# A new order of the stages in all five programs of a two-layer gated transformer kernel

**Trace summary.** How to read it: one execution, slowest core, us unless ns; L and a number is a source line. 1 busy time by engine, 2 the same in 40 slices (tenths; PEclk the granted TensorE clock), 3 DMA queues, 4 the chain that set the end, 5 groups by cost and what they waited for, 6 DMA issues and landing times.

```text
span 155.0 us, 5009 instructions; the slowest of 8 cores (150.3 to 155.0 us)
## 1 busy us (share of the span) xinstructions
PE 137.3 (89%) x1964; PEld 102.2 (66%) x1964; DVE 122.4 (79%) x278; ACT 113.5 (73%) x218; POOL 90.3 (58%) x161
## 2 busy tenths in 40 slices
PE   0939779998899899999999998776899999999993
PEld 0216435755435375677978886565788998989982
DVE  5498679989989999799987679687956999895421
ACT  3355999899998786885889897893687768555910
POOL 0477043993477676848708569684504758484950
PEclk9995999999999999999999999998589999999999
DMA  4999999999999000000848000000000000010010
GB/s 81 249 261 314 303 279 322 259 416 294 270 282 304 27 4 0 4 0 6 311 118 324 0 4 0 4 0 6 4 0 0 4 2 4 3 37 34 0 38 34
DMA packets 6807, 17.84 MB, mean 115 GB/s; under 512 B 1832, under 2 KB 3368, under 8 KB 6016
## 3 DMA queue, kind: packets, MB, share of 16 engines
q1 hardware_dynamic: 6784, 17.52, 37.8%
HBM read 16.99 MB, written 0.52 MB: 113 GB/s over the span
## 4 chain that ended last, share of the span: by engine, by line
PE 69%; DVE 15%; ACT 7%; issue 4%; DMA 3%; SPq 1%; DVEq 0%; ACTq 0%
PE bank L1506 9%; PE bank L1463 8%; PE bank L1291 7%; PE bank L1229 5%; PE bank L1404 4%; DMA xs<-in_x 3%; PE bank L1088 3%; DVE w1T L1891 3%; DVE arena L1664 3%; PE bank L1256 2%; PE bank L1392 2%; PE bank L1340 2%; PE bank L1133 2%; PE bank L1069 2%; ACT arena L823 2%
## 5 line engine op out<-in xcount | busy, mean ns | idle before, releaser
L212 POOL TENSOR_TENSOR arena<-arena,half 128x1 f32<-128x1 f32 x16 | 10.1, 628 | 18.6 <-DVE arena L201 18.6
L1463 PE MATMUL bank<-arena,w1T 128*128 128x128 f16 x264 | 17.7, 227 | 0.8 <-DVE arena L1802 0.8
L1463 PEld LDWEIGHTS bank<-arena,w1T 128*128 128x128 f16 x264 | 16.2, 102 | 1.0 <-issue 1.0
L1506 PE MATMUL bank<-w2T,arena 128*128 128x256 f16 x132 | 15.1, 273 | 0.0
L1506 PEld LDWEIGHTS bank<-w2T,arena 128*128 128x128 f16 x132 | 12.9, 98 | 1.5
L980 ACT ACTIVATE arena<-bank,late 128x128 f32<-128x128 f32 x44 | 12.6, 369 | 1.5 <-PE bank L1463 1.5
L1664 DVE TENSOR_REDUCE arena<-bank 128x8 f32<-128x512 f32 x16 | 10.8, 686 | 3.8 <-PE bank L1133 3.7
L708 POOL TENSOR_TENSOR arena<-arena 128x512 f16<-128x512 f32 (+1 forms) x12 | 12.0, 1020 | 2.7 <-ACT arena L992 2.6
L1056 PE MATMUL bank<-wA 128*128 128x512 f16 x26 | 9.8, 494 | 3.9 <-DVE wA L1568 3.9
L229 ACT ACTIVATE arena<-xs,arena 128x256 f32<-128x256 f32 x16 | 9.6, 601 | 4.6 <-POOL arena L214 4.4
L724 POOL TENSOR_TENSOR arena<-arena 128x512 f16<-128x512 f32 x8 | 11.1, 1395 | 3.2 <-ACT arena L926 3.1
(11 more groups left out here) (213 smaller groups left out, 378.1 us busy)
## 6 DMA issues: line engine op xcount, KB each, us to landing
arena<-in_w SPq DMA_DIRECT2D x3, 1024.0 KB, 11.9
arena<-in_Wq SPq DMA_DIRECT2D x3, 512.0 KB, 9.0
arena<-in_Wo SPq DMA_DIRECT2D x3, 512.0 KB, 10.4
arena<-in_w1T SPq DMA_DIRECT2D x1, 1408.0 KB, 6.8
arena<-in_w2T SPq DMA_DIRECT2D x1, 1408.0 KB, 6.7
halves<-in_halves SPq DMA_DIRECT2D x1, 1280.0 KB, 14.3
arena<-in_Cq SPq DMA_DIRECT2D x3, 384.0 KB, 8.4
arena<-in_Dq SPq DMA_DIRECT2D x3, 192.0 KB, 7.9
```

What stands on the lines that cost most here:

```text
L212: g.tensor_tensor(ln.rs[:, p, :], ln.ve[:, p, :], half[:, :], ALU.pow).then_inc(ln.rstd, 1)
L1463: last = pe.matmul(bank[HID4[(p + c) % 2]][:, (j - j0) * P:(j - j0 + 1) * P], w1T[:, wp, k, j * P:(j + 1) * P], xT4[:, p, xp, k, :], start ...
L1506: last = pe.matmul(bank[OUT4[t]][:, 0:D], hs[:, p, hp, j * P:(j + 1) * P], w2T[:, wp, j, :], start=False, stop=(j == EB - 1 and n == 2))
```

**Timings so far.**

| | before |
|---|---|
| time, median of 3 | 156.62 us (156.3 to 157.53) |
| profiled execution | 156.77 us |
| span of its slowest core | 155.0 us (the eight: 150.3 to 155.0) |
| TensorE busy | 137.3 us, 89% |
| VectorE busy | 122.4 us, 79% |
| ScalarE busy | 113.5 us, 73% |
| GpSimd busy | 90.3 us, 58% |
| chain that ended last, by engine | PE 69%, DVE 15%, ACT 7%, issue 4%, DMA 3% |

**Reference program.**

```python
# x: (64, 64, 256), ctx: (64, 64, 64); gates g_xattn, g_ffn: two values each
x = x + tanh(g_xattn[0]) * attention0(layernorm(x), ctx, ctx)   # 32 query heads, 8 key heads, width 8
x = x + tanh(g_ffn[0])   * ternary_ffn(layernorm(x))            # bit_linear: silu(gate) * val, then out; hidden 1024
x = x + tanh(g_xattn[1]) * latent_attention(layernorm(x), ctx)  # 16 heads; per head w_kc_q, W_qr, W_kr, w_kc_kv; Wq, Wo
x = x + tanh(g_ffn[1])   * experts(layernorm(x))                # 8 experts of 176, the top 2 of each row

def bit_linear(x, w, b):
    gamma_x = clip(max(abs(x), axis=-1), 1e-05)
    x_dq = clip(round(x * 127 / gamma_x), -128, 127) * gamma_x / 127
    gamma_w = clip(mean(abs(w)), 1e-05)
    w_dq = clip(round(w / gamma_w), -1, 1) * gamma_w
    return einsum('bsd,hd->bsh', x_dq, w_dq) + b

def latent_attention(hidden_q, kv_c):
    q_big = einsum('bshk,hkq->bshq', (hidden_q @ Wq.T) in heads, w_kc_q)
    q_r = einsum('bshq,hqr->bhsr', q_big, W_qr)
    k_r = einsum('bld,hdr->bhlr', kv_rope, W_kr)
    attn = softmax(q_r . k_r)
    return einsum('bhsd,hkd->bshk', attn @ kv_rope, w_kc_kv) @ Wo.T
```

**Modification.** It changes only the numbers that `in_order` is given, in all five programs; no instruction is added, left out or altered, and each program keeps the number of its stage calls. On SyncE the loads of the early constants and of the first keys go ahead of the third part of x. On VectorE the first tile's queries and keys come ahead of the later tiles' statistics, the zeros for `keep_warm` are written later, and the second `w1_low` goes from between two steps of `l_rsum` to behind them. On ScalarE both `w2_high` calls come later. On TensorE the 26 `keep_warm` calls are spread differently. Most other stages move by a few places. The core of the diff:

```diff
             in_order(
-                (rows_in, (0, 1, 2)),
-                (keys_in, (3, 7)),
-                (early_in, (4,)),
-                (weights_in, (5, 8, 9)),
-                (context_in, (6,)),
+                (rows_in, (0, 1, 4)),
+                (keys_in, (3, 5)),
+                (early_in, (2,)),
+                (weights_in, (6, 8, 9)),
+                (context_in, (7,)),
...
             in_order(
-                (normalise(a, ln1, a_qh), (0, 1, 5, 10)),
-                (k_high, (2, 9)),
+                (normalise(a, ln1, a_qh), (0, 3, 9, 17)),
+                (k_high, (2, 5)),
...
-                (w2_high, (119, 123)),
+                (w2_high, (124, 133)),
...
-                (e_silu(2), (133, 141, 153, 165)),
+                (e_silu(2), (132, 141, 152, 164)),
...
             in_order(
-                (keep_warm, (0, 1, 2, 3, 4, 5, 6, 7, 8, 10, 11, 16, 17, 18, 20, 21, 22, 23, 24, 26, 27, 38, 40, 42, 50, 56)),
-                (a_trans, (9, 14, 32, 51)),
-                (a_pass1(0), (12, 29, 43, 65)),
+                (keep_warm, (0, 1, 2, 3, 4, 6, 7, 9, 11, 13, 14, 15, 17, 18, 19, 23, 27, 29, 31, 34, 36, 40, 41, 47, 51, 54)),
+                (a_trans, (5, 12, 35, 58)),
+                (a_pass1(0), (8, 21, 42, 65)),
...
-                (l_recips(0), (144, 156, 165, 175)),
-                (l_recips(1), (147, 159, 168, 177)),
+                (l_recips(0), (144, 155, 165, 174)),
+                (l_recips(1), (147, 158, 167, 177)),
...
             in_order(
                 (init, (0,)),
-                (init_warm, (2,)),
-                (sums1, (1, 5, 8, 9)),
-                (moments1, (3, 6, 11, 15)),
-                (variance1, (4, 7, 13, 17)),
-                (a_qhigh, (10, 14, 20, 32)),
-                (a_qnlow, (12,)),
-                (k_low, (16, 27)),
-                (a_keys_high, (18, 24)),
+                (init_warm, (6,)),
+                (sums1, (1, 4, 11, 22)),
+                (moments1, (2, 5, 14, 24)),
+                (variance1, (3, 7, 18, 28)),
+                (a_qhigh, (8, 13, 26, 33)),
+                (a_qnlow, (9,)),
+                (k_low, (10, 23)),
+                (a_keys_high, (12, 16)),
...
-                (w1_low, (147, 158)),
-                (l_rsum(0), (136, 145, 156, 166)),
-                (l_rsum(1), (137, 146, 157, 169)),
-                (l_rsum(2), (138, 148, 159, 171)),
-                (l_context(0), (141, 154, 165, 175)),
-                (l_context(1), (142, 155, 167, 177)),
-                (l_final, (149, 161, 172, 181)),
+                (w1_low, (146, 159)),
+                (l_rsum(0), (134, 144, 156, 166)),
+                (l_rsum(1), (137, 147, 157, 168)),
+                (l_rsum(2), (138, 148, 158, 169)),
+                (l_context(0), (141, 154, 165, 174)),
+                (l_context(1), (142, 155, 167, 176)),
+                (l_final, (149, 160, 171, 181)),
```

More of the change, by code:

```diff
@@ L494, in _ @@
             in_order(
-                (rows_in, (0, 1, 2)),
-                (keys_in, (3, 7)),
-                (early_in, (4,)),
-                (weights_in, (5, 8, 9)),
-                (context_in, (6,)),
-                (head_query, (10, 15, 20, 22)),
-                (head_out, (11, 17, 21, 23)),
-                (late_in, (16,)),
+                (rows_in, (0, 1, 4)),
[3 more added lines that the diff above has]
+                (context_in, (7,)),
+                (head_query, (10, 14, 20, 21)),
+                (head_out, (11, 17, 22, 23)),
+                (late_in, (13,)),
                 (halves_in, (18,)),
-                (tables_in, (12,)),
-                (bias_in, (13,)),
-                (rope_swapped, (14,)),
+                (tables_in, (15,)),
+                (bias_in, (12,)),
+                (rope_swapped, (16,)),
                 (rope_keys, (19,)),
@@ L727, in _ @@
             in_order(
[L728 to L749, removed]
+                (zero_corners, (0, 15, 18)),
+                (bias_zero, (1,)),
@@ new lines, in _ @@
+                (rstd(g, ln1), (2, 3, 5, 11)),
+                (a_qnlow, (4, 8, 13)),
+                (zero_values, (6,)),
+                (a_values, (7, 10, 19, 24)),
+                (a_keys_late, (9, 16)),
+                (bias_scale, (20,)),
+                (bias_parts, (21, 25, 28)),
+                (router_weights, (49,)),
+                (rstd(g, ln2), (17, 23, 32, 36)),
+                (f_rparts, (26, 30, 35, 38)),
+                (b2_scale, (22,)),
+                (f_xbias, (33, 40, 44, 46)),
@@ L750, in _ @@
+                (zero_blocks, (12, 14)),
+                (f_round, (34, 37, 41, 47)),
+                (l_keys, (29, 27, 31)),
+                (rstd(g, ln3), (39, 45, 51, 52)),
+                (l_values, (48, 42, 50)),
+                (b2_parts, (43, 53, 56)),
+                (l_plow(0), (54, 57, 61, 66)),
+                (l_plow(1), (55, 58, 62, 67)),
                 (l_clow(0), (59, 64, 69, 72)),
-                (l_clow(1), (60, 65, 70, 73)),
-                (rstd(g, ln4), (63, 68, 74, 76)),
@@ L753, in _ @@
-                (e_comb, (71, 75, 80, 84)),
-                (e_low(0), (77, 81, 85, 88)),
+                (l_clow(1), (60, 65, 70, 74)),
+                (rstd(g, ln4), (63, 68, 73, 76)),
+                (e_comb, (71, 75, 81, 84)),
+                (e_low(0), (77, 80, 85, 88)),
                 (e_low(1), (78, 82, 86, 89)),
@@ L995, in _ @@
             in_order(
-                (normalise(a, ln1, a_qh), (0, 1, 5, 10)),
-                (k_high, (2, 9)),
+                (normalise(a, ln1, a_qh), (0, 3, 9, 17)),
+                (k_high, (2, 5)),
                 (a_qevac, (4, 6)),
-                (gates, (3,)),
+                (gates, (1,)),
                 (absolute_sum, (7, 13, 20)),
[L1001 to L1030, removed]
-                (w2_high, (119, 123)),
[L1032 to L1036, removed]
@@ L1037, in _ @@
-                (e_ctev, (137, 145, 155, 159)),
-                (e_silu(2), (133, 141, 153, 165)),
-                (e_high(0), (142, 151, 158, 163)),
-                (e_high(1), (143, 152, 160, 164)),
+                (a_nmax, (8, 15, 24, 37)),
+                (a_exps(0), (10, 18, 28, 41)),
+                (a_exps(1), (11, 19, 30, 42)),
+                (a_exps(2), (12, 21, 32, 44)),
+                (a_exps(3), (14, 22, 35, 45)),
+                (a_oevac, (16, 26, 40, 47)),
+                (u_out, (23, 36, 54, 68)),
@@ new lines, in _ @@
+                (v_out, (25, 39, 58, 70)),
+                (ternary_out, (31, 34, 46)),
+                (wa_high, (29, 43, 61, 73)),
+                (wb_high, (33, 49, 65, 77)),
+                (normalise(a, ln2, f_tr), (27, 38, 55, 62)),
+                (f_xevac, (48, 52, 60, 67)),
+                (f_silu(0), (50, 56, 63, 71)),
+                (f_silu(1), (51, 57, 66, 74)),
+                (f_hevac, (59, 69, 76, 82)),
+                (l_keys_high, (53, 64)),
+                (normalise(a, ln3, l_tr), (72, 78, 85, 92)),
@@ new lines, in _ @@
+                (l_tevac, (75, 79, 89, 95)),
+                (l_qevac(0), (80, 83, 93, 99)),
+                (l_qevac(1), (81, 87, 96, 106)),
+                (l_nmax, (88, 94, 104, 112)),
+                (l_values_high, (84, 86)),
+                (l_exps(0), (90, 98, 108, 116)),
+                (l_exps(1), (91, 101, 109, 117)),
+                (w1_high, (97, 107)),
+                (l_revac(0), (100, 110, 118, 127)),
+                (l_revac(1), (102, 111, 120, 130)),
+                (l_chigh(0), (103, 113, 121, 131)),
@@ new lines, in _ @@
+                (l_chigh(1), (105, 115, 123, 134)),
+                (w2_high, (124, 133)),
+                (normalise(a, ln4, e_tr), (114, 122, 135, 145)),
+                (e_tevac, (119, 125, 140, 147)),
+                (e_tanh, (128, 139, 151, 157)),
+                (e_silu(0), (126, 136, 148, 155)),
+                (e_silu(1), (129, 138, 149, 161)),
+                (e_ctev, (137, 144, 156, 159)),
+                (e_silu(2), (132, 141, 152, 164)),
+                (e_high(0), (142, 150, 158, 163)),
@@ L1041, in _ @@
+                (e_high(1), (143, 153, 160, 165)),
                 (e_high(2), (146, 154, 162, 166)))
@@ L1511, in _ @@
             in_order(
-                (keep_warm, (0, 1, 2, 3, 4, 5, 6, 7, 8, 10, 11, 16, 17, 18, 20, 21, 22, 23, 24, 26, 27, 38, 40, 42, 50, 56)),
-                (a_trans, (9, 14, 32, 51)),
-                (a_pass1(0), (12, 29, 43, 65)),
[L1515 to L1526, removed]
-                (scale_sums, (59,)),
[L1528 to L1531, removed]
@@ L1532, in _ @@
-                (b_product, (74, 92, 108, 121)),
-                (f_trans, (93, 99, 105, 111)),
-                (f_prod(0), (95, 100, 107, 113)),
+                (keep_warm, (0, 1, 2, 3, 4, 6, 7, 9, 11, 13, 14, 15, 17, 18, 19, 23, 27, 29, 31, 34, 36, 40, 41, 47, 51, 54)),
+                (a_trans, (5, 12, 35, 58)),
+                (a_pass1(0), (8, 21, 42, 65)),
```

(151 more changed lines are left out.)

**Forecast.** TensorE, busy 89% of the span, was taken to bound the kernel where it is fed, so gains come only from its waits and lost clock: 156.6 - 0.5 - 1.0 - 1.5 = 153.6 us, range 150.6 to 156.6.

**Outcome.** Change in run time: -3.3%.

The changed kernel takes 151.94 us, the median of four runs (151.29 to 152.52); the kernel before takes 157.07 in four (156.3 to 160.0). The ratio is 0.967, with a 95% interval of 0.959 to 0.976. So it is faster by 3.3%, or about 5.1 us. The 160.0 us were not among the three runs behind the 156.62 us on record before; against those three the ratio of the medians would be 0.970. The ratios and the counts of core readings of the experiments leave out runs in which one die ran slow or that took over 1.5% more than the fastest of their kernel.

What follows compares the result with a forecast made beforehand.

Steps and rivals of the forecast that it cites:

- three terms: Gains at the start, 0.5 us; at 100 to 110 us, 1.0 us; and from TensorE's clock, 1.5 us.
- the clock: Core 2 against core 3: a filled gap at 105 us makes the clock loss rarer; 1.5 of 4.7 us counted.
- The place of the second conversion: VectorE, 100 to 110 us: second w1_low behind the reciprocal step saves 1.5 us, context product takes back 0.5; 1.0 left.
- The start: First queries and keys: earlier loads and key product priced at 1.0 us, part lost waiting for ternary weights; 0.5 counted.
- this risk: At the start: the warm-up tile is zeroed later and the clock may suffer; no size given.
- The way to the other side: Later w2 conversions delay the last tile's residual; TensorE gap some 3 us, lost clock; about 158.5 us; slower by over 1%: 0.13.

Runs made afterwards that it cites:

- the first experiments: Four runs: second w1_low moved alone in the kernel before, 0.989; put back in the changed kernel, 0.972; wait filled, 0.986; old order to 60 us, new behind, 0.963.

**Why the prediction was right in sum and off in its parts.**

The forecast was 153.6 us, 3.0 us less than before; it measured 151.94, and against the kernel before beside it the gain was 5.1 us. Direction and range held. That the sum came near is in part luck: one of its three terms came to nothing, one move that helps was not in it, and the clock gave more than was counted. The parts:

- **The main cause.** TensorE waits 1.8 us less near 100 us, and so keeps the clock that this wait cost. The gain lies behind 60 us: with the old order up to there and the new one behind it the kernel took 0.963 of the time before (0.950 to 0.976), with the new order up to there and the old one behind it 0.996 (0.991 to 1.001). On each core's own path most of it is one stretch of TensorE's program at 97 to 107 us, from the third tile's row sums and the fourth tile's scores to the next context product. It took 7.2 us on each of the eight cores before and 5.2 after, because a wait of 1.79 us and one of 0.32 became one of 0.34. Behind it a core that keeps its clock takes 45.4 to 45.6 us to the end, not 46.1. And the clock that the long wait cost is kept. Before, in runs beside the first experiments, 45 of 72 readings (one core in one run) had a mean clock of 0.98 or less; after, 0 of 32. One such loss costs a core 2.6 us (11.19 against 8.60 us for the same matmuls), and the slowest core gives the time.

- **The place of the second conversion was right, but it is one of two moves that shorten the stretch.** The prediction counted 1.5 us for taking the 2.52 us low half of w1 out from between two small steps of the reciprocal, less 0.5 for the next context product, which now stands behind the conversion: 1.0. Moved alone, the first wait fell by all of its 1.79 us and the second rose from 0.32 to 1.39, so each term was too small and their difference in the waits is 0.7; the stretch took 6.3 us for 7.2, and the kernel was 1.1% faster (0.989). The change also does the third tile's row sums on TensorE ahead of the fourth tile's scores, which gives them to VectorE 1.4 us earlier, and the prediction never spoke of it. That exchange alone gave 0.987 and a stretch of 5.8 us, with the conversion still in its old place; 0.2 us were lost again to a longer wait ahead of it. The two together gave 5.2 us, so they nearly add up, and 0.982. In the changed kernel the conversion's place matters less: put back there, the stretch took 5.4 us on six cores and 6.2 on two, and the kernel 0.972 of the time before instead of 0.967, which the intervals don't tell apart.

- **The size of the conversion was read as its own.** 2.52 us is 1.61 us of work and about 0.9 us of standing behind GpSimd; in its new place it took 1.61 on every core. The small step behind it took 1.11 us for 0.22; it now comes first and still takes 1.04. The prediction took the row's length as a fixed price. This is the blocking that the Trainium skill describes in "SBUF — State Buffer", section "Who interferes with whom"; the trace agrees by these numbers. It doesn't go away with the move: GpSimd's subtraction took 2.25 us instead of 1.09 when the conversion came first. Only who stands changed.

- **The clock was right in kind and too small.** The prediction counted 1.5 of the 4.7 us between two cores, since some core might still lose it. Not all of the 4.7 was this loss: 2.6 us was, and 2.0 us stood there before it, from a later arrival of x (1.06) and the half clock at 10 to 16 us. After, no reading of 32 had a mean of 0.98 or less. That the wait is the cause is shown by filling it: with 8 matmuls in it that nobody reads no core in 16 readings had a mean of 0.98 or less, and a core took 150.4 us, what a core that kept its clock took before. The time of that kernel (0.986, 0.969 to 1.003) isn't clear of noise, so what the kept clock alone is worth is not shown by time. The Trainium skill says in "TensorE: Matmul & The Clock Gate", Part 1, that the throttled state is the default and activity releases it; the filled wait agrees. The wait doesn't lose the clock every time: all eight cores of the profile before had the same 1.79 us, and four lost it. Between cores that kept their clock, the median fell from 151.1 to 148.6 us, so of some 5 us about half is shorter work for each core. The other half is how far the slowest core stood behind such cores; that this is mostly the late loss is inferred from its size, 2.6 us.

- **The start was mis-sized.** 0.5 us were counted for an earlier first product of queries and keys. The prediction read its waits from the core where x came latest: VectorE waited 1.96 us there and 0.26 to 1.60 on the others. The product does start earlier, at 9.9 against 10.8 us in the median of the eight cores. But nothing arrived: the first scores of the first attention start at 15.7 against 15.9 us, and with the new front and the old back cores with a full mean clock ended at 150.6 us at best, against 150.3 before, with a ratio of 0.996. One reason shows in the rows: the zeros come later, the warm-up begins at 4.96 instead of 3.62 us on the same core, and at 7.07 the eight first transposes still take 1.06 us, against 0.61 before, at the lower of the clock's two levels. The prediction named this risk without pricing it. What it missed is the other side: a loss of the clock in the stretch of 8 to 18 us, on two cores of the profile before, is rare with the new front. Mean clocks that hold one (0.985 to 0.99, or 0.97 and less with the late one) stood in 23 of 72 readings before, in 3 of 32 after and in 4 of 56 with the new front alone. In the profile of the old front and the new back five cores had it and ended at 150.3 us or more, and the rest at 147.5 to 148.4.

- **The way to the other side didn't come.** The later w2 conversions stayed hidden: TensorE was busy for all 30 us of 110 to 140, on every core.

Still open is what the other moves behind 60 us do. With the two exchanges alone the kernel took 0.982 of the time before, with all of them 0.963, and the core that ends first took 148.7 against 147.5 us. Of this 0.8 us lie behind the context product; a wait of 0.85 us that became 0.62 is a part of it.

**What to carry to other kernels.**

When an engine waits for a short step, count the whole serial stretch behind it, from the product that starts it, and not only the odd long instruction in it: here starting the stretch earlier took 1.4 us out of TensorE's path (less 0.2 ahead of it), and taking the long instruction out 0.9. What a wait loses at one place, look for at the next: 1.1 of 1.8 us came back there. Compare an instruction's length with the same one elsewhere in the trace before it is priced; here a VectorE row that was longer only beside a GpSimd row was a queue, and moving it shifted the wait to the other engine. Read a start wait on all cores before it is priced. Read the clock core by core and over many runs when the slowest core is the metric, and tell a wait's length from its price in clock by filling it with idle matmuls once.

**What wasn't expected of the hardware.**

- VectorE and GpSimd stood for each other over whole instructions: 2.52 us for 1.61, 1.11 for 0.22, and on GpSimd 3.62 us for two of 1.09.
- A wait of TensorE of 1.8 us in a stretch that was otherwise nearly full lost the clock on four of the eight cores of one execution, and 45 of 72 readings had a mean clock of 0.98 or less; with 0.51 us in its place it was 1 of 24, beside 36 of 72 for the kernel before.
- The loss costs more than the wait: 2.6 us against 1.79.
- The mean granted clock read 1.000 on a core whose matmuls went at the lower level until 13.7 us: eight transposes took 1.06 us there at 11.56 us, and 0.61 at the higher level.
